# A shared FFN and 64 routed experts: from two stages after one another to one stage

**Profiler page.** How to read it: one execution, slowest core, us unless ns; L and a number is a source line. 1 busy time by engine, 2 the same in 40 slices (tenths; PEclk the granted TensorE clock), 3 DMA queues, 4 the chain that set the end, 5 groups by cost and what they waited for, 6 DMA issues and landing times. The chain is left out here.

```text
span 3449.4 us, 59493 instructions
## 1 busy us (share of the span) xinstructions
PE 2928.8 (85%) x19969; PEld 2092.0 (61%) x19969; DVE 2259.5 (66%) x6090; ACT 1606.3 (47%) x2364; POOL 725.1 (21%) x854
## 2 busy tenths in 40 slices
PE   6768999999999477499673775999489999999998
PEld 5654444444444266399442664556278888888887
DVE  5548999999998288591223885344366666666665
ACT  2323767777777345244001553455334444444443
POOL 0011122222212133234674221222100000000000
PEclk9886999999999677599655998899789999999999
DMA  6776555665562388733675886655424242424241
GB/s 175 222 213 86 97 91 83 96 95 87 92 94 50 114 282 276 260 128 122 161 159 140 256 279 221 193 155 162 140 62 122 68 117 62 121 63 120 62 104 44
DMA packets 413439, 472.12 MB, mean 137 GB/s; under 512 B 91728, under 2 KB 300656, under 8 KB 412016
## 3 DMA queue, kind: packets, MB, share of 16 engines
q1 hardware_dynamic: 401408, 445.35, 50.0%
q0 software_dynamic: 10240, 14.16, 2.4%
q10 hardware_dynamic: 1648, 10.81, 0.9%
HBM read 271.95 MB, written 197.71 MB: 136 GB/s over the span
## 5 line engine op out<-in xcount | busy, mean ns | idle before, releaser
L529 ACT ACTIVATE att_pr<-att_e_ps 128x1024 f32<-128x1024 f32 (+2 forms) x640 | 567.2, 938 | 204.1 <-PE att_e_ps L581 204.0
L557 PE MATMUL att_m_ps<-att_ks,att_qs 63*128 63x512 f32 (+3 forms) x1536 | 466.1, 433 | 40.9 <-PEq L39 32.3
L491 DVE CUSTOM_DVE_ANT_0 att_kept<-att_m_ps,att_causal 128x256 f32<-128x256 f32 (+3 forms) x1024 | 448.5, 488 | 49.4 <-DVEq L39 21.9
L557 PEld LDWEIGHTS att_m_ps<-att_ks,att_qs 63*128 63x128 f32 x1536 | 234.6, 189 | 371.4 <-DVE att_mx L494 148.3
L494 DVE TENSOR_REDUCE att_mx<-att_m_ps 128x1 f32<-128x512 f32 x512 | 323.4, 684 | 21.5 <-PE att_m_ps L557 17.4
L601 PE MATMUL att_o_ps<-att_pr,att_vs 128*32 128x512 f32 (+3 forms) x3072 | 329.3, 502 | 3.4 <-issue 1.7
L470 POOL TENSOR_SCALAR_AFFINE_SELECT att_pr<-att_pr 128x256 f32<-128x256 f32 (+1 forms) x384 | 181.3, 484 | 698.6 <-PEq L572 695.0
L2566 ACT ACTIVATE fin_hh<-fin_hid 128x512 fp32r<-128x512 f32 x192 | 121.4, 632 | 415.4 <-DVE fin_hid L2412 302.1
L581 PE MATMUL att_e_ps<-att_qs,att_ks 64*128 64x512 f32 (+3 forms) x1536 | 269.3, 377 | 5.7 <-PEq L39 2.9
L2305 POOL TENSOR_TENSOR fin_rs<-fin_ve,fin_mhalf 128x4 f32<-128x4 f32 x48 | 48.3, 1007 | 941.3 <-POOLq L39 941.3
L2408 DVE TENSOR_TENSOR fin_hid<-fin_gate,fin_u_ps 128x512 f32<-128x512 f32 x192 | 131.6, 685 | 149.2 <-ACT fin_gate L2560 83.0
(11 more groups left out here) (317 smaller groups left out, 7040.2 us busy)
## 6 DMA issues: line engine op xcount, KB each, us to landing
fin_raw<-weights SPq DMA_DIRECT2D x32, 1024.0 KB, 12.6
att_qs<-q_high SPq DMA_DIRECT2D x128, 128.0 KB, 4.6
att_ks<-k_high SPq DMA_DIRECT2D x128, 128.0 KB, 6.0
attended<-att_ot SPq DMA_DIRECT2D x64, 256.0 KB, 2.0
exp_w<-w SPq DMA_DIRECT2D x128, 128.0 KB, 2.9
lqk_a<-acc SPq DMA_DIRECT2D x32, 512.0 KB, 6.2
attended<-lin_ot SPq DMA_DIRECT2D x32, 512.0 KB, 3.6
fin_x<-x SPq DMA_DIRECT2D x32, 512.0 KB, 4.7
```

What stands on the lines that cost most here:

```text
L491: e.tensor_tensor_reduce(kept[:, n % MBUF, 0:w], m_ps[:, n % MBUF, 0:w], causal[:, BLK - w:], 1.0, -3e38, ALU.add, ALU.max, mx[:, h, at, q ...
L529: e.activation(out, src, ACT.Exp).then_inc(exp_done, 1)
L557: e.matmul(m_ps[:, (2 * i + n) % MBUF, 0:w], qs[rows, j, p, q * P:(q + 1) * P], ks[rows, j, p, h * BLK:h * BLK + w], start=True, stop=True ...
```

**Starting point.**

| | us |
|---|---|
| median of 3 runs | 3452.65 (3443.32 to 3454.3) |
| the profiled execution's own time | 3451.12 |
| its span in the trace | 3449.4 |
| PE busy | 2928.8 (85%) |
| DVE busy | 2259.5 (66%) |
| ACT busy | 1606.3 (47%) |
| POOL busy | 725.1 (21%) |
| mean granted clock of TensorE | 0.891 |

**Task.**

```python
T = B * S; CAP = 2 * ((T * K + E - 1) // E)          # 96, with T = 512, K = 6, E = 64
logits = x @ router_weight.T
scores = sigmoid(logits)
_, top_idx = top_k(scores + expert_bias[None, :], K)
top_scores = take_along_axis(scores, top_idx, axis=1)
probs = top_scores / (sum(top_scores, axis=-1, keepdims=True) + 1e-20)
flat_e = top_idx.reshape(-1)
order = argsort(flat_e); sorted_e = flat_e[order]; token_of = order // K
counts = bincount(flat_e, length=E); offsets = cumsum(counts) - counts
pos = arange(t * K) - offsets[sorted_e]
valid = pos < CAP                                     # the first 96 tokens of each expert
slot = where(valid, sorted_e * CAP + pos, E * CAP)
xs = zeros((E * CAP + 1, h)).at[slot].set(x[token_of])[:-1].reshape(E, CAP, h)
hmid = gelu(einsum('ech,ehf->ecf', xs, w1))
y = einsum('ecf,efh->ech', hmid, w2).reshape(E * CAP, h)
pair_w = where(valid, probs.reshape(-1)[order], 0.0)
out = zeros((t, h)).at[token_of].add(y[minimum(slot, E * CAP - 1)] * pair_w[:, None])
shared = gelu(x @ sw1.T) @ sw2.T
return out + shared
```

**Patch.** The two stages become one, `phase_shared_and_experts`. The products of the shared network are cut into 128 pieces. 44 pieces come first; then 32 pairs of experts follow, with 2 or 3 of the other 84 pieces between the steps of each. The flags of four neighbouring tokens are packed into one key, so that the first search reads 1024 values on a partition; after the joining of the halves the 96 keys are unpacked to 384 values, and a third search takes the 96 tokens from them. The shared output goes to a tensor of its own, both accumulators are filled with zeros (16 transfers of 1 MB, issued one after each of the first 16 pieces), and the next stage loads three tensors and adds twice. GELU of a hidden piece is computed twice, once for the high part and once in full precision; the low part is subtracted on GpSimd for the first 6 blocks and on VectorE for the others. There are 3 buffers of hidden products instead of 4.

```diff
...
+def phase_shared_and_experts(nc, xh_d, xl_d, s1_d, s2_d, mt_d, sh_d, acc0_d, acc1_d, xg_d, w1_d, w2_d):
     HALF = N // 2
+    PACK = 4
+    GROUPS = HALF // PACK
+    WORD = 2 ** PACK
     ROUNDS = CAP // 8
+    NF = SF0 // P
+    NB = 2 * B
+    PAIRS = E0 // 2
+    SETS = 3
+    NW = 2 * SETS
+    HB = 3
+    ALONE = 44
+    ON_POOL = 6
+    REST = 2 * NF * NB - ALONE
+    def piece(k):
+        row, part = k // NF, k % NF
+        if row == 0:
+            return "hidden", 0, part
+        if row == 2 * NB - 1:
+            return "output", NB - 1, part
+        return ("hidden", (row + 1) // 2, part) if row % 2 else ("output", row // 2 - 1, part)
+    def pieces(n):
+        return range(ALONE + n * REST // PAIRS, ALONE + (n + 1) * REST // PAIRS)
+    with Phase(nc, "moe") as ph:
+        h_ps = ph.ps("h_ps", [P, HB, BLK])
+        t_ps = ph.ps("t_ps", [P, 2, KC, CAP])
+        eh_ps = ph.ps("eh_ps", [P, 2, CAP])
+        ey_ps = ph.ps("ey_ps", [CAP, 2, C])
...
+                def load_experts(n):
+                    for expert in (2 * n, 2 * n + 1):
+                        e.dma_start(w1[:, expert % NW], w1_d.rearrange("e (k p) f -> e p k f", p=P)[expert]
+                                    ).then_inc(ew_loaded[n % SETS], 16)
+                        e.dma_start(w2[:, expert % NW], w2_d[expert]).then_inc(ew_loaded[n % SETS], 16)
+                def follow(k):
+                    kind, m, part = piece(k)
+                    if kind == "hidden" and part == NF - 1 and m + 2 < NB:
+                        e.wait_ge(h_ready, NF * (m + 1))
+                        load(m + 2)
+                    if kind == "output" and part == TPB - 1:
+                        e.wait_ge(out_copied, 2 * (m + 1))
+                        e.dma_start(sh_v[m // 2, m % 2], out[:, m % 2]).then_inc(out_stored[m % 2], 16)
+                e.dma_start(w1f[:], s1_d).then_inc(w_loaded[0], 16)
+                load(0)
+                e.dma_start(w2f[:], s2_d).then_inc(w_loaded[1], 16)
+                load(1)
+                for n in range(SETS):
+                    load_experts(n)
+                for k in range(ALONE):
+                    follow(k)
                 e.wait_ge(local_ready, 1)
                 e.dma_start(both[:, 1], val[E0:P]).then_inc(moved, 16)
+                for n in range(PAIRS):
+                    for k in pieces(n):
+                        follow(k)
+                    if n + SETS < PAIRS:
+                        e.wait_ge(ey_ready, n + 1)
+                        load_experts(n + SETS)
                 for j in range(2):
+                    e.wait_ge(out_stored[j], 16 * B)
 
...
+                for m in range(ON_POOL):
+                    for f in range(NF):
+                        e.wait_ge(gelu_done, NF * m + f + 1)
+                        e.tensor_tensor(hl[:, m % 2, f], hg[:, m % 2, f], hh[:, m % 2, f].bitcast(fp32), ALU.subtract
+                                        ).then_inc(pool_low, 1)
+                def gather(n):
+                    for expert in (2 * n, 2 * n + 1):
+                        e.indirect_dma_start(xs[:, expert % NW], None, xg_d,
+                                             bass.IndirectOffsetOnAxis(ap=slots[:, expert:expert + 1], axis=0)
+                                             ).then_inc(gathered[n % SETS], 16)
+                e.wait_ge(zeros_stored, 16 * ZEROS)
+                e.wait_ge(slots_ready, 1)
+                gather(0)
+                gather(1)
+                for n in range(PAIRS):
+                    if n + 2 < PAIRS:
+                        gather(n + 2)
                     for j in range(2):
+                        expert = 2 * n + j
+                        e.wait_ge(scaled, expert + 1)
+                        if n:
+                            e.wait_ge(added[j], n * 16)
+                        e.indirect_dma_start(accs[j], bass.IndirectOffsetOnAxis(ap=slots[:, expert:expert + 1], axis=0),
+                                             y[:, expert % NW], None, compute_op=ALU.add).then_inc(added[j], 16)
+                for j in range(2):
+                    e.wait_ge(added[j], 16 * PAIRS)
...
                 def largest(dst, src):
                     for r in range(ROUNDS):
                         step(e.max(dst[:, 8 * r:8 * r + 8], src))
                         step(e.match_replace(src, dst[:, 8 * r:8 * r + 8], src, -1.0))
+                def pack():
+                    member = chosen[:].rearrange("p (g i) -> p g i", i=PACK)
+                    step(e.scalar_tensor_tensor(bits[:], member[:, :, 0], 2.0, member[:, :, 1], ALU.mult, ALU.add))
+                    for i in range(2, PACK):
+                        step(e.scalar_tensor_tensor(bits[:], bits[:], 2.0, member[:, :, i], ALU.mult, ALU.add))
+                    step(e.scalar_tensor_tensor(key[:], bits[:], 0.0, early[:], ALU.is_gt, ALU.mult))
+                    step(e.tensor_tensor(key[:], key[:], bits[:], ALU.add))
+                def unpack():
+                    step(e.tensor_scalar(group[:], first[:], 1.0 / WORD, -(WORD - 1) / (2.0 * WORD), ALU.mult, ALU.add))
+                    step(e.tensor_scalar(group[:], group[:], 2.0 ** 23, -2.0 ** 23, ALU.add, ALU.add))
+                    step(e.scalar_tensor_tensor(left[:], group[:], -float(WORD), first[:], ALU.mult, ALU.add))
+                    step(e.tensor_scalar(group[:], group[:], float(PACK), None, ALU.mult))
+                    for i in range(PACK):
+                        weight = float(2 ** (PACK - 1 - i))
+                        step(e.tensor_scalar(bit[:], left[:], weight, None, ALU.is_ge))
+                        step(e.scalar_tensor_tensor(token[:, :, i], group[:], -float(i), bit[:], ALU.add, ALU.mult))
+                        step(e.scalar_tensor_tensor(left[:], bit[:], -weight, left[:], ALU.mult, ALU.add))
+                for n, (high, low, full) in enumerate(((w1h, w1l, w1f), (w2h, w2l, w2f))):
+                    e.wait_ge(w_high, n + 1)
+                    step(e.tensor_tensor(low[:], full[:], high[:].bitcast(fp32), ALU.subtract))
+                    e.sem_inc(w_split, 1)
+                e.wait_ge(choice_loaded, 32)
+                e.wait_ge(iotas_ready, 2)
+                pack()
                 largest(val[:], key[:])
                 step(e.tensor_scalar(val[:], val[:], 0.0, None, ALU.max))
+                e.sem_inc(local_ready, 1)
+                step(e.tensor_scalar(first[:], val[0:E0], 0.0, float(WORD * GROUPS), ALU.is_gt, ALU.mult))
                 step(e.tensor_tensor(both[:, 0], val[0:E0], first[:], ALU.add))
                 e.wait_ge(moved, 16)
                 largest(first[:], both[:].rearrange("e h c -> e (h c)"))
                 step(e.tensor_scalar(first[:], first[:], 0.0, None, ALU.max))
+                unpack()
+                largest(first[:], token[:].rearrange("e c i -> e (c i)"))
+                step(e.tensor_scalar(first[:], first[:], 0.0, None, ALU.max))
+                step(e.tensor_scalar(left[:], first[:], 0.0, None, ALU.is_equal))
+                step(e.tensor_tensor(left[:], left[:], slot_no[:], ALU.mult))
                 step(e.tensor_scalar(first[:], first[:], -1.0, float(N), ALU.mult, ALU.add))
+                e.tensor_tensor(first[:], first[:], left[:], ALU.add).then_inc(list_ready, 1)
                 e.wait_ge(list_turned, 1)
+                e.tensor_copy(slots[:], i_ps).then_inc(slots_ready, 1)
+                def low(k):
+                    kind, m, f = piece(k)
+                    if kind == "hidden" and m >= ON_POOL:
+                        e.wait_ge(gelu_done, NF * m + f + 1)
+                        e.tensor_tensor(hl[:, m % 2, f], hg[:, m % 2, f], hh[:, m % 2, f].bitcast(fp32), ALU.subtract
+                                        ).then_inc(dve_low, 1)
+                for n in range(PAIRS):
+                    ks = pieces(n)
+                    e.wait_ge(x_turned, n + 1)
+                    e.tensor_copy(xt[:].rearrange("p j k c -> p (j k c)"), t_ps[:].rearrange("p j k c -> p (j k c)")
+                                  ).then_inc(xt_ready, 1)
+                    low(ks[0])
+                    low(ks[1])
+                    for j in range(2):
+                        e.wait_ge(ey_ready, n + 1)
+                        expert = 2 * n + j
+                        e.tensor_scalar(y[:, expert % NW], ey_ps[:, j], xs[:, expert % NW, C + expert:C + expert + 1],
+                                        None, ALU.mult).then_inc(scaled, 1)
+                    for k in ks[2:]:
+                        low(k)
             @block.scalar
...
+                def follow(k):
+                    kind, m, part = piece(k)
+                    if kind == "hidden":
+                        e.wait_ge(h_ready, NF * m + part + 1)
+                        src = h_ps[:, (NF * m + part) % HB]
+                        e.activation(hh[:, m % 2, part], src, ACT.Gelu_apprx_tanh)
```

(149 more changed lines are left out.)

187 lines of the change are left out of this document (25 added, 162 removed).

**Outcome.** The kernel now needs 1.6% less time.

| | us |
|---|---|
| after, median of 4 runs | 3395.93 (3387.51 to 3401.67) |
| before, median of 4 runs | 3453.48 (3443.32 to 3454.37) |
| ratio after / before | 0.9838, 95% interval 0.981 to 0.9866 |
| the profiled execution's own time, its span | 3387.51, 3385.8 |

The change makes the kernel 57.5 us faster by medians. The profiled execution is the fastest of its four, so traces show a little more (63.6 us by spans).

A forecast was written before the change was run, and what follows sets the result against it. TensorE was to bound the pairs, slightly above GpSimd: 65 + 10 + 32 + 208 = 315 us against 395 us, gaining 80 us. Less 17 us for the next stage, net 63 us: 3390 us, range 3342 to 3432 us.

The forecast's parts named there:

- The cause of the gain: Merged stage: the remaining 84 pieces of shared products (124 us) run inside GpSimd's pace for the expert pairs, about 6 us each.
- The pace of the pairs: 32 expert pairs: TensorE needs 3.9 us of pieces plus 2.6 us of own products, 6.5 us a pair, 208 us.
- The 44 pieces ahead of the pairs: Start of the merged stage: 65 us of pieces plus about 10 us lost to 16.8 MB of zeros.
- The rest of the slot list that nothing hides: Between the 44 pieces and the pairs: the copy queued behind the last piece exposes 32 us in all.
- The two searches on VectorE: Within the exposed slot list: 24 operations on 192 values, 8.5 us, and 24 on 384 values, 13 us.
- copy, unpacking, transpose and first gathers: Within the exposed slot list: 10 us charged for unpacking, the transpose and the first gathers.
- The next stage: Stage after the pairs: reads 8.4 MB more and adds once more on GpSimd; 17 of 27 us of transfer charged.

**Why the prediction was right in sum, and which steps missed.**

The time was forecast at 3390 us (3342 to 3432), a gain of 63 us; it came out at 3395.9 us, a gain of 57.5 us.

**The cause of the gain was right: the shared products run in the time that GpSimd needs for the gathers and scatters of the experts.** This overlap is the main cause of the measured gain. Before the change each of 32 pairs of experts took 6 us of GpSimd's issues (4.8 us busy and the gaps), while TensorE was busy for 136 of 190 us at clock 0.59. With all 128 pieces of the shared products put ahead of the pairs, and the rest of the change kept, the kernel took 3503.1 us (one run), against 3444.5 us before the change on the same chip. There the 32 pairs took 191.1 us with no piece between them; with 84 pieces between them they took 207.6 us. So 84 pieces, which took 122 us ahead of the pairs, cost 16.5 us between them.

**The pace of the pairs was forecast as 6.5 us from TensorE's sum, and was 6.49 us.** The sum, 3.9 us of pieces and 2.6 us of the pair's own products at full clock, was slightly above GpSimd's 6 us. The trace shows TensorE busy for 193.5 of 207.6 us at clock 0.99, which is 6.05 us a pair; the other 0.44 us are waits, such as 9.9 us in all for gathers. So TensorE sets the pace as forecast, and the agreement to 0.01 us is luck.

**The 44 pieces ahead of the pairs were forecast at 75 us, 10 of them lost to 16.8 MB of zeros that are stored beside them; they took 87 us.** The mechanism was right, the size was not: a block of the shared input, queued among 16 MB of zeros at a DMA share of 1.04, arrived so late that TensorE stood for 18.2 us, and the first 5.3 us of products ran at a granted clock of 0.50. With the zeros stored in the attention stage instead, the wait was gone, the pieces took 69 us, the whole stage 19.2 us less, and the kernel was 17 us faster (ratio 0.9788 instead of 0.9838). The size could have been read from a row of before: the next stage moved 271 GB/s at a share of 0.86, so 16.8 MB are 53 us of full DMA in a stretch of 65 us that also has loads, weights and stores to move.

**The rest of the slot list that nothing hides, from a copy between partitions to the first pair, was forecast at 32 us and was 39.6 us.** The cause was right: the copy is queued in SyncE behind the last of the 44 pieces, and VectorE stood for 40.6 us until it came. With the copy issued 24 pieces earlier and nothing else changed, TensorE's gap fell to 16.2 us, the stage by 28.0 us and the kernel's time by 29 us. The two searches on VectorE in it were sized nearly right (24.8 us with their small loads and gaps, against 21.5); copy, unpacking, transpose and first gathers took 15 us instead of 10.

**Not in the sum: an earlier first product, and luck in the total.** The first product comes 17.4 us behind the first weight load instead of 27.8 us, a gain of 10.4 us that hid half of the two misses above. In both kernels it waits for the shared input and not for the weights, which were ready 8.0 us ahead of it before and, with only the first of them waited for, 10.5 us after; the input's load now goes ahead of the second weights and of the zeros. No run separates the two. What the sum did cover, from the first product to the end of the next stage, gained 39.0 us in the traces (57.4 less 18.4) and not 63; the earlier start, and 11 us in the last stage that nothing explains, brought the gain near the forecast. That the total came out within 6 us is so in part luck.

**The next stage: size right, reason wrong.** 17 us were charged to the transfer of 8.4 MB (the shared output, now a tensor of its own), and nothing to the second addition on GpSimd that goes with it; the stage took 18.4 us more (261.8 against 243.4 us). It was run without each and without both: 258.1 us without the transfer, 236.4 without the second addition, 247.0 without either. So the transfer costs 3.7 us beside two additions and gains 10.6 us beside one; the second addition costs 11.1 us without the transfer and 25.4 us with it. The DMA engines were no limit: the stage was fastest at their highest share, 0.95, with all three tensors loaded. The 3.6 us by which the kernel with neither is above the one before the change were not explained.

The second addition costs time mainly because VectorE waits for its sum: 17.5 us, against 2.2 us before the change. Besides, VectorE's own addition, 1.21 us alone, takes up to 3.3 us beside one of GpSimd. That was so before the change already: it took 29.1 us in all before, 31.3 us after, and 18.2 us only in the kernel with the transfer and a single addition, where the two engines do not meet. So of the 25.4 us between that kernel and the kernel after, VectorE's busy time accounts for 11.9 us (205.4 against 193.5), and the rest is waiting; of the 18.4 us that the change added, busy time accounts for 4.2 us (205.4 against 201.2).

**Left open.** The stages told of here, from the loads of the shared network to the end of the next stage, explain 49.4 us of the 63.6 us by which the two traces differ. 10.9 us more lie in the last stage, whose code did not change: from the first to the last high part of its hidden products (`fin_hh`) it took 908.9 us in the trace of before and 898.0 us after, with TensorE idle for 2 of 300 us in the one and for none in the other. It is no scatter of single runs, as the five kernels with other edits on top of the change took 897.7 to 898.4 us there, and the one without overlap 901.7 us. No run told why. Nor was the packing of the keys taken back alone. The first search took 106 us on 4096 keys, more than the 87 us of the pieces that now cover it, so the overlap as it stands is likely to need the packing; that is argued and not shown.

**What to carry to other kernels.**

When one stage is held by the issues of one engine and the next by TensorE, a step of the merged loop costs what the fuller of the two engines has to do in it: here 6.5 us on TensorE against 6.0 us on GpSimd, so add up both before merging. Then look at the ends: bulk stores beside the first loads of a stage, and a small copy at the end of a queue full of other waits, made the stage 19 and 28 us longer than it was with their issues moved and nothing else changed. A second elementwise pass on GpSimd is charged for where it meets VectorE and what waits for it, not by its bytes: here the pass cost 11 to 25 us and its load 4 us at most.

**What the hardware did that was not expected.**

- A VectorE addition with two inputs in SBUF (128 x 1024, 1.21 us) that starts 0.14 us after a GpSimd addition of the same size takes 3.30 us, and the GpSimd one behind it 3.25 instead of 2.36 us. Leaving out a load made a stage slower (247.0 against 236.4 us), as the two then met more often (31.7 against 18.2 us for 15 such additions on VectorE).
- The DMA engines moved 411 GB/s at a share of 1.04 while megabyte stores of zeros went beside loads; a load issued there at 1447.1 us took 30.7 us to land, where the median of its kind is 5.9 us.
- GpSimd's pace for the pairs did not change with TensorE's clock: 190 us at 0.59, 191.1 us at 0.50.
